# A norm's mean by tiles, a variance in one piece, and idle-bank matmuls in two gaps of TensorE

## What was changed

The mean of the first norm (`sum_mean`) waits for the sums tile by tile and adds each tile's matmuls to both halves as it comes. Both halves of the variance of the first and the second norm are issued in the second third of their slot; before, the second half stood in the last third, behind a B broadcast. `keep_pace` issues 28 bf16 matmuls (128x512) in slot 1 and 14 in slot 3, ahead of the C broadcast of that slot, into bank PO, where nothing reads them.

```diff
+        PACE_FIRST, PACE_SECOND = 28, 14
...
+            def keep_pace(count):
+
+                for _ in range(count):
+                    pe.matmul(banks(PO), one_row(0), bcs[:, 0, 0:HALF], start=True, stop=True)
+
+            def sum_mean(b):
+
+                for j in range(CT):
+                    pe.wait_ge(acc_done, (b + 1) * (K * N * CT) + (j + 1))
+                    for s in range(NH):
+                        mm = pe.matmul(banks(PY + s), mean_w[:].broadcast_to([P, P]), acc[:, j, s * HALF:(s + 1) * HALF],
+                                       start=(j == 0), stop=(j == CT - 1))
+                        if j == CT - 1:
+                            mm.then_inc(ln_mean, 1)
...
                 if part == 0:
+                    if m == 1:
+                        keep_pace(PACE_FIRST)
+                    if m == T_NORM:
+                        keep_pace(PACE_SECOND)
...
                 if part == 1:
                     if m == 1:
-                        norm_var(b * 3, xln, 0)
+                        for s in range(NH):
+                            norm_var(b * 3, xln, s)
                     if m == T_NORM:
-                        norm_var(b * 3 + 1, tmp, 0)
+                        for s in range(NH):
+                            norm_var(b * 3 + 1, tmp, s)
...
                 if part == 2:
                     if m == 0:
-
-                        pe.wait_ge(acc_done, b * (K * N * CT) + (K * N * CT + CT))
                         pe.wait_ge(y_read, b * (E_B * CT) + 1)
-                        for s in range(NH):
-                            norm_mean(PY, acc, s)
-                    if m == 1:
-                        norm_var(b * 3, xln, 1)
+                        sum_mean(b)
...
-                    if m == T_NORM:
-                        norm_var(b * 3 + 1, tmp, 1)
```

## The program it belongs to

```python
x = x + _L0_conv_ref(_gn(x), ...)     # scans in K=4 directions, N=16 states each; then:
#   yc = (yc - mean_c(yc)) * rsqrt(mean_c((yc - mu)**2) + 1e-5) * ln_weight + ln_bias ; gelu
t = _to_tokens(x)
t = t + _L1_attn_ref(_ln_t(t), ...)   # _ln_t: (v - mean_c) / sqrt(var_c + 1e-5)
t = t + _L1_ffn_ref(_ln_t(t), ...)    # top 2 of 4 experts, 384 -> 1536 -> 384
```

## Baseline

| what | value |
|---|---|
| time, median of 3 (lowest, highest) | 4258.57 us (4257.79, 4259.75) |
| the profiled execution: its time, its span | 4258.86 us, 4256.9 us |
| busy: TensorE, VectorE, ScalarE, GpSimd | 81%, 76%, 47%, 71% |
| granted TensorE clock, mean of the span | 0.899 |
| granted clock, 820 to 907 us (norms of image 1 beside the scan of image 2) | 0.76 |
| granted clock, 907 to 1700 us | 0.95 |
| granted clock, 3540 to 3640 us (norms of image 4, no scan) | 0.79 |
| tail: GpSimd's last sums, tiles 0 and 1 | 4.63 us from 3542.66 |
| tail: GpSimd's last sum, tile 2 | 2.34 us from 3549.67 |
| tail: first variance on TensorE, both halves | 6.82 us from 3566.06 |

### Its profile

One profiled execution on the slowest core, in us unless ns is written; L12 is line 12 of the kernel. 1 busy time (PEld: TensorE's weight loads), 2 busy tenths in 40 slices (PEclk: granted clock), 3 DMA queues, 4 the chain that ended last, 5 costly groups with the idle time before them and its releaser, 6 DMA issues.

```text
span 4256.9 us, 27160 instructions
## 1 busy us (share of the span) xinstructions
PE 3463.3 (81%) x9240; PEld 1609.8 (38%) x9240; DVE 3223.3 (76%) x2098; ACT 2017.0 (47%) x2105; POOL 3023.7 (71%) x1422
## 2 busy tenths in 40 slices
PE   5666666477999999487999997688999995899999
PEld 2222222135434333154344342363333332644443
DVE  5999899889888888989898889898898994100000
ACT  2434344354665657455756565455656553211111
POOL 3888788789888889798988898798899893000000
PEclk8777778779999999688999998798999997999999
DMA  2111111111222223112332232112232330012222
GB/s 80 56 45 45 44 45 65 51 35 58 100 98 99 95 99 103 60 36 73 106 110 87 99 113 81 45 62 80 95 106 94 100 101 34 23 52 74 75 77 70
DMA packets 79409, 316.23 MB, mean 74 GB/s; under 512 B 9244, under 2 KB 16284, under 8 KB 79272
## 3 DMA queue, kind: packets, MB, share of 16 engines
q1 hardware_dynamic: 79272, 314.51, 21.8%
HBM read 306.55 MB, written 7.93 MB: 74 GB/s over the span
## 4 chain that ended last, share of the span: by engine, by line
PE 34%; DVE 30%; ACT 17%; issue 9%; POOL 8%; DMA 0%; SPq 0%; DVEq 0%; POOLq 0%; ACTq 0%
DVE h L1021 18%; PE ps L1525 12%; PE ps L1546 9%; ACT ps L655 6%; DVE dbu L1006 6%; POOL h L514 5%; POOL acc L535 3%; ACT L655 3%; PE ps L1257 3%; ACT hid L796 2%; PE ps L1389 2%; ACT L796 2%; PE ps L1421 2%; PE ps L1442 1%; ACT dt L645 1%
## 5 line engine op out<-in xcount | busy, mean ns | idle before, releaser
L1021 DVE TENSOR_TENSOR_SCAN h<-ps,dbu 128x1024 f32<-128x1024 f32 x768 | 1756.1, 2287 | 203.6 <-ACT ps L655 149.4
L514 POOL TENSOR_TENSOR h<-h,cbc 128x1024 f32<-128x1024 f32 (+1 forms) x768 | 1519.5, 1984 | 432.6 <-DVE h L1021 430.9
L655 ACT ACTIVATE ps<-dt,ch 128x1024 f32<-128x1024 f32 x768 | 858.8, 1118 | 1418.0 <-DVE h L1021 1416.1
L535 POOL TENSOR_TENSOR acc<-acc,h 128x1024 f32<-128x1024 f32 x602 | 1428.5, 2386 | 92.6 <-DVE h L1033 60.4
L1546 PE MATMUL ps<-hid,ring 128*128 128x512 f32 x2304 | 1071.6, 605 | 2.2 <-DVE x L1164 2.2
L1525 PE MATMUL ps<-xln,ring 128*128 128x512 f32 x2304 | 1048.0, 599 | 27.1 <-ACT dt L645 19.6
L1006 DVE TENSOR_TENSOR dbu<-dtu,ps 128x1536 f32<-128x1536 f32 (+2 forms) x576 | 897.3, 1558 | 95.7 <-PE ps L1354 94.3
L1525 PEld LDWEIGHTS ps<-xln,ring 128*128 128x128 f32 x2304 | 440.0, 192 | 551.3 <-issue 515.4
L1546 PEld LDWEIGHTS ps<-hid,ring 128*128 128x128 f32 x2304 | 444.3, 194 | 527.6 <-issue 490.4
L796 ACT ACTIVATE hid<-ps,b_sb 128x512 f32<-128x512 f32 x384 | 253.9, 685 | 442.5 <-PE ps L1525 440.6
L1354 PE MATMUL ps<-bcs,sel 128*128 128x512 bf16 (+2 forms) x576 | 223.1, 387 | 289.0 <-DVE dbu L1006 179.5
(11 more groups left out here) (136 smaller groups left out, 2140.2 us busy)
## 6 DMA issues: line engine op xcount, KB each, us to landing
ring<-in_wpk SPq DMA_DIRECT2D x192, 768.0 KB, 4.2
cbc<-c_rows SPq DMA_DIRECT2D x256, 512.0 KB, 3.7
spare<-in_x SPq DMA_DIRECT2D x7, 1536.0 KB, 8.1
out<-x SPq DMA_DIRECT2D x4, 1536.0 KB, 6.7
ring<-qk_rows SPq DMA_DIRECT2D x4, 576.0 KB, 6.0
ring<-in_wqkv SPq DMA_DIRECT2D x4, 576.0 KB, 7.0
tmp<-in_gmat SPq DMA_DIRECT2D x4, 448.0 KB, 3.4
u<-in_x SPq DMA_DIRECT2D x1, 1536.0 KB, 9.0
```

Source lines behind the costliest of these rows:

```text
L514: pool.tensor_tensor(h[:, j, first:], h[:, j, first:], cbc[:, n % 2, first:], ALU.mult).then_inc(hc_done, 1)
L535: pool.tensor_tensor(acc[:, j, :], so_far[:, j, :], h[:, j, :], ALU.add).then_inc(acc_done, count)
L655: act.activation(banks(DA, 2), dt[:, k % 2, j, :], ACT.Exp, scale=nega[:, j, n + k * N:n + k * N + 1]).then_inc(da_done, 1)
L1021: dve.tensor_tensor_scan(rev(h[:, j, :], k), rev(banks(DA, 2), k), rev(dbu[:, n % 2, j, :], k), 0.0, ALU.mult, ALU.add).then_inc(scan_done, 1)
```

## On the chip

The kernel needs nearly the same time, 0.24% less.

| | before | after |
|---|---|---|
| time, median (lowest to highest), 12 runs each | 4258.76 us (4257.03 to 4260.58) | 4249.15 us (4245.24 to 4252.74) |
| the profiled execution: its time, its span | 4258.86 us, 4256.9 us | 4248.31 us, 4246.2 us |
| granted TensorE clock, mean of the span | 0.899 | 0.903 |

The ratio is 0.9976 with a 95% interval of 0.9969 to 0.9984: 10.2 us less (7 to 13). The kernel is faster, inside the range given, by less than the 15.6 us forecast (4258.57 less 4243).

What follows compares the result with a forecast made beforehand. VectorE's wait for ScalarE's roots was taken to bound image starts, every step of both norms the tail; 13 us at three starts and 4.4 net in the tail, in all 17, less a little, gave 4243 us, range 4237 to 4253.

Steps and rivals of the forecast that it cites:

- Pacing fits the gaps and keeps the clock up.: Image starts: 28 matmuls take 6.0 us inside a 6.92 us gap, 14 take 3.0 inside the second; TensorE's clock stays up.
- pacing at the half clock: Strongest way to slower: 28 matmuls take 12 us, outlast the gap, delay broadcasts 5 us and more per start; about 4285 us.
- The second norm's scale: Images 2, 3 and 4: first-norm variance ends about 1.7 us earlier, second 2.6 us; three starts give 3 x 4.3 us.
- The mean by tiles gives nothing at the starts and 5.2 us in the tail.: Sums are finished early at starts; in the tail 1.8 of 7.00 us stay behind the last sum, 5.2 us saved.
- The 14 matmuls cost 2.3 us in the tail.: Tail, second norm: the 14 matmuls stand between the mean and a variance that waited only 0.70 us; 2.3 us lost.
- the tail's norms: Tail: 5.2 us saved at the mean, 1.5 at the paced first variance, 2.3 lost at the second; net 4.4 us.
- 13 us saved at three starts are kept, less a little.: Starts of images 2, 3 and 4: earlier scales move everything behind them, 13 us; a little is absorbed by later waits.

## Afterwards

### Why the prediction was right, and why the gain was smaller

The kernel became 10.2 us faster (ratio 0.9976, interval 0.9969 to 0.9984), where 15.6 us were forecast with a range of 5.6 to 21.6. The direction and the work at the image starts and in the tail were read rightly; that their gains are kept was not. **The main cause of the outcome:** the change shortens the first ten slots of each image by some 5.6 us (16.7 over three images), and 12.7 of these are lost again between slots 10 and 44, in stretches with a lower granted clock of TensorE. 6.6 of the 12.7 us are one place, slot 29, where the clock falls to half and had not fallen before. Six idle matmuls put into the gap of TensorE there, behind a wait that frees their bank, brought the kernel from 0.9976 to 0.9957 of the time before, 18.3 us less. What the changed kernel keeps is 3.5 us in the images and 6.3 us in the tail, 4.5 of them in its norms.

- *Pacing fits the gaps and keeps the clock up.* Right. 28 matmuls took 6.21 us, and not the 12 us of pacing at the half clock, in a gap of 6.92, 14 took 3.19 in one of 4.31, and the two variances ran in 5.31 us each at the full clock, where they had taken 6.8 and 7.8. The second norm's scale came 4.3, 4.3 and 4.5 us earlier beside images 2, 3 and 4, where 4.3 was forecast; of these 13.1 us 11.3 are left at slot 5. The pacing does this nearly alone: without it, with the variances joined, the first five slots were 0.0 to 0.8 us shorter; with it alone, 2.8 to 4.0 (3.6 to 3.9 in the whole change). Joined without pacing, the variance mostly moves VectorE's wait, from the roots (0.62 us left) to the broadcast behind it (2.64 us in the second norm beside image 2).
- *The mean by tiles gives nothing at the starts and 5.2 us in the tail.* Right. The sums are long finished at a start, and in the tail only 1.98 us of the mean remain behind the last sum, 5.0 us saved. Without pacing the tail's norms were 5.5 us shorter than before.
- *The 14 matmuls cost 2.3 us in the tail.* Right in kind and near in size: the squares were ready at 3581.93 us and the variance began at 3584.06, 2.1 us later. Net, the tail's norms gave 4.5 us where 4.4 were forecast.
- *13 us saved at three starts are kept, less a little.* This step failed. The terms of the forecast made 17.4 us and it took off 1.8 for later waits; the later slots took 13.1 (12.7 of them between slots 10 and 44). What the images kept was 3.5 us. VectorE, ScalarE and GpSimd did the same work in slots 28 to 32, and so did TensorE, but four of its records took 3.78 us instead of 1.98 behind an equal gap of 2.22 us. TensorE is busy there for nine tenths of the time (53.7 of 58.4 us), so the fall reaches the scans through the broadcasts: VectorE waited 0.43 and 1.95 us for two of the next ones, where it had waited for neither.
- *What made the clock fall there.* Not the added matmuls, not the joined variance: it fell in the kernel with the joined variance and no pacing, in the one with the pacing and the variance as before, and in the kernel before with its starts shortened by scaling only 192 of each 512 columns on VectorE. In the last, slots 28 to 32 took the same 60.6 us in all three images, and the time was only 3.8 us less, out of a gross lead of 17.9 us (slots 0 to 10). The pacing alone gained 9.8 us in the first five slots of the three images and ended at a ratio of 1.0001. Nor is it a wait that swallows any lead: with the gap filled, the stretch took 58.4 us again.
- *Gains the forecast did not have.* Slots 5 to 10 (attention) became 1.5 to 1.9 us shorter per image, 5.3 us in all, at a clock of 0.85 to 0.87 instead of 0.81, and did so with the shortened starts alone too, but not with the pacing alone. Another 1.8 us came behind the tail's norms and 0.8 us ahead of image 2, where the change does nothing. Where the clock falls moved for better and for worse, and the forecast counted neither. That the time lies inside the range is in part luck: the gains that were forecast, 11.3 us in the first five slots and 4.5 in the tail, less the 13.1 us given back, leave 2.7 us, outside the range.

The Trainium skill (TensorE: Matmul & The Clock Gate, What's actually happening) says that the clock is set by how busy the array has been of late and has two levels, 1.2 and 2.4 GHz. The trace agrees as to the levels: at a granted clock of 0.50 a record of a 128x512 fp32 matmul comes 0.86 us behind the one before it, at 1.00 it is 0.43 us.

What stays open: what decides whether the clock falls in slot 29. Without pacing it fell beside images 3 and 4, whose first five slots were 0.2 and 0.0 us shorter, and not beside image 2, with 0.8 us; with the pacing alone beside 2 and 4 and not 3; so the size of the lead does not order these cases. All ten falls in the four kernels that have them came 0.2 to 0.7 us behind the end of this gap. Each kernel's falls are read from one execution of it. The fall around slots 36 to 44 was not isolated; those slots got 1.7 us longer in two images and 1.7 us shorter in the third. Nor was the 4.4 us of slots 10 to 16, which the kernel with the shortened starts alone shows too (3.9 us).

### To carry to other kernels

A saving ahead of a stretch that TensorE bounds is not kept by itself: compare the granted clock and the length of each later stretch before and after, with the same number of records. Where a stretch with the same work got longer at a lower clock, look for the gap of TensorE just ahead of the first doubled record and fill it in a bank that nobody reads then; here six matmuls in one gap of 2.2 us per image added some 8 us to the 10 of the whole change; no other gap was tried. In a stretch without such company, as this tail, idle matmuls stand in front of real ones as soon as the wait is shorter than they are (2.1 us here).

### What the hardware showed

- TensorE's clock fell behind an idle gap of 2.22 us between busy stretches in one kernel and not in another, with the same matmuls on both sides of it. With the gap cut to 0.78 us and six small matmuls behind it, it stayed up in all three images.
- One such fall cost 2.2 us of the program's time, through matmuls of 0.43 us per record that took 0.86. The granted clock there was 0.50, from 1.00.
- The changed kernel's runs spread over 7.5 us (4245.24 to 4252.74), those of the kernel before over 3.6 us; of 25 further runs of the kernel before 24 lie within 3.4 us, and one took 4264.68.
